# Small routing tables, padding rows and one image's residual rows done at other expert steps

**Profile.** How to read it: one execution, slowest core, us unless ns; L and a number is a source line. 1 busy time by engine, 2 the same in 40 slices (tenths; PEclk the granted TensorE clock), 3 DMA queues, 4 the chain that set the end, 5 groups by cost and what they waited for, 6 DMA issues and landing times. The chain is left out here.

```text
span 1186.3 us, 24662 instructions
## 1 busy us (share of the span) xinstructions
PE 1136.0 (96%) x8066; PEld 1057.7 (89%) x8067; DVE 777.0 (65%) x1876; ACT 553.6 (47%) x1002; POOL 255.5 (22%) x313
## 2 busy tenths in 40 slices
PE   6999999999999999999999988999899999999995
PEld 5898899988998988998988987999899999999994
DVE  5666466785475776467764679577877667766662
ACT  3442343543343532444532447776676445554542
POOL 3010000110140100231100513236423232323231
PEclk9999999999999999999999999999999999999998
DMA  5001000020010020110100451358675254245338
GB/s 173 1 1 36 1 1 1 2 72 1 17 61 2 1 72 1 39 38 1 36 1 1 140 187 25 59 127 234 192 200 128 50 129 116 57 120 127 55 60 288
DMA packets 70631, 84.65 MB, mean 71 GB/s; under 512 B 11664, under 2 KB 62096, under 8 KB 70544
## 3 DMA queue, kind: packets, MB, share of 16 engines
q1 hardware_dynamic: 57104, 66.22, 17.8%
q0 software_dynamic: 13440, 17.32, 8.0%
HBM read 55.31 MB, written 29.25 MB: 71 GB/s over the span
## 5 line engine op out<-in xcount | busy, mean ns | idle before, releaser
L1716 PE MATMUL ps<-w2s,hs 128*128 128x256 f32 x1728 | 251.6, 280 | 17.3 <-DVE hs L1682 16.5
L1716 PE MATMUL ps<-xt,w1s 128*128 128x256 f32 x1746 | 256.7, 283 | 2.5 <-issue 2.4
L1716 PEld LDWEIGHTS ps<-w2s,hs 128*128 128x128 f32 x1728 | 222.3, 189 | 22.7 <-DVE hs L1682 14.4
L1716 PEld LDWEIGHTS ps<-xt,w1s 128*128 128x128 f32 x1746 | 225.8, 189 | 3.3 <-issue 3.2
L1034 ACT ACTIVATE h<-ps,b1t 128x256 f32<-128x256 f32 x288 | 136.5, 477 | 125.5 <-PE ps L1716 70.9
L773 POOL DMA_INDIRECT acc_rows<-y_w,now_s x72 | 119.0, 1652 | 167.6 <-ACT y_w L1052 106.1
L1680 DVE CAST hs<-h 128x256 fp32r<-128x256 f32 x288 | 88.0, 306 | 95.3 <-ACT h L1034 54.5
L1682 DVE TENSOR_TENSOR hs<-h,hs 128x256 fp32r<-128x256 f32 x288 | 123.6, 429 | 9.9
L1716 PE MATMUL ps<-xs,wh 128*128 128x512 f32 x384 | 121.4, 397 | 1.7 <-issue 1.7
L1716 PEld LDWEIGHTS ps<-vk,pr 128*128 128x128 f32 x768 | 95.9, 190 | 4.7 <-DVE pr L1536 2.5
L1716 PE MATMUL ps<-vk,pr 128*128 128x256 f32 x768 | 97.1, 282 | 1.8 <-DVE pr L1536 1.8
(11 more groups left out here) (248 smaller groups left out, 1721.2 us busy)
## 6 DMA issues: line engine op xcount, KB each, us to landing
w1r<-in_w SPq DMA_DIRECT2D x13, 1024.0 KB
w2r<-in_w SPq DMA_DIRECT2D x13, 1024.0 KB
xg<-sorted_rows SPq DMA_DIRECT2D x38, 272.0 KB
b2t<-in_b SPq DMA_DIRECT2D x37, 128.0 KB
xn<-in_x SPq DMA_DIRECT2D x4, 1024.0 KB, 5.0
acc_rows<-r_out SPq DMA_DIRECT2D x4, 1024.0 KB, 5.0
rows<-acc_rows SPq DMA_DIRECT2D x8, 512.0 KB, 5.3
out_tokens<-cols_out SPq DMA_DIRECT2D x8, 512.0 KB, 5.5
```

What stands on the lines that cost most here:

```text
L1716: ins = t.matmul(out, left[l], right[r], start=first and n == 0, stop=last and n == 2, **more)
```

**Old kernel.**

| | before |
|---|---|
| median of 3 runs | 1186.88 us (1186.76 to 1188.88) |
| the profiled execution: time, span | 1187.99 us, 1186.3 us |
| granted TensorE clock, mean | 0.992 |
| PE busy | 1136.0 us, 96% |
| DVE busy | 777.0 us, 65% |
| ACT busy | 553.6 us, 47% |
| POOL busy | 255.5 us, 22% |
| DMA moved | 84.65 MB, 71 GB/s over the span |

**Computes.**

```python
x = conv_attention(x)            # group norm, q/k/v by 1x1 convolutions, softmax, output product, + normed x
t = tokens(x)                    # 4 images of 1024 tokens, 256 wide
t = t + attention(layernorm(t))  # residual MLPs on q, k, v; softmax over the queries axis; output product
t = t + moe(layernorm(t))        # the part below
x = from_tokens(t)

def moe(x):                      # 8 experts, each token goes to 2 of them
    xf = (layernorm(x) * g + b).reshape(4096, 256)
    w, idx = top_k(softmax(xf @ gate_w), 2)
    for e in range(8):
        y = gelu(xf @ w1[e] + b1[e]) @ w2[e] + b2[e]     # 256 -> 1024 -> 256
        out += combine[:, e:e + 1] * y                   # zero where e was not chosen
    return x + out
```

**Modification.** The tables for the later steps are built at other chunks, the padding rows are written in other portions, the last image's residual rows go out two steps later, and in the last image DVE makes the low parts of the first weight pieces ahead of `max2` instead of behind it.

```diff
-        TABLE_AT = {(5, 2): 0, (5, 4): 1, (5, 6): 2, (9, 2): 3}
+        TABLE_AT = {(5, 2): 0, (5, 6): 1, (6, 3): 2, (10, 2): 3}
-        PADS_AT = {6: (0, 1), 7: (2, 3, 4), 9: (5, 6, 7, 8)}
-        ROWS_OUT_AT = 8
+        PADS_AT = {6: (0, 1), 7: (2, 3), 8: (4, 5), 9: (6, 7, 8)}
+        ROWS_OUT_AT = 10
@@ vector, image(), the loop over the row tiles
                         values2(i)
                         lo2(i)
+                    if last:
+                        for piece in EARLY.get(i, ()):
+                            w_piece(0, 0, 0, piece)
                     if i + 2 < NT:
                         max2(i + 2)
                     if last:
                         if i == 0:
                             table_a1()
                         if i == 1:
                             table_a2()
-                        for piece in EARLY.get(i, ()):
-                            w_piece(0, 0, 0, piece)
```

**Effect.** The kernel needs nearly the same time, 0.49% less.

The kernel after takes 1181.35 us, the median of 6 runs (1178.76 to 1184.77). In the same rounds the kernel before took 1188.16 us (1186.76 to 1189.88). The ratio is 0.9951, with a 95% interval of 0.9937 to 0.9966, so 5.8 us (4.0 to 7.5) were gained. The execution that was profiled is the slowest of the six, 1184.77 us: its trace shows where time goes, but not the usual sum. Of all executions of this case one, of 6001 us, lies far outside the rest; it belongs to the kernel with two tables moved alone, whose ratio leaves it out.

What follows compares the result with a forecast made beforehand. TensorE, busy 96% of the span, was taken to bound the expert steps, losing time in gaps. Credits of 0.9 + 0.3 + 0.6 + 1.3 + 1.2 = 4.3 us gave 1182.6 us, range 1178.5 to 1186.6.

Steps and rivals of the forecast that it cites:

- the four sources named: Gains credited: last image 0.9 and 0.3 us, `table_b3` 0.6, `table_old` 1.3, DMA traffic 1.2 us.
- Weight pieces ahead of the last `max2`: Last image: pieces fit DVE's idle time before `max2`, credited 0.9 us, plus 0.3 us for matmuls at a lower clock.
- `table_b3` out of step 5: Expert step 5: the table left a 0.90 us TensorE gap because DVE was late; moving it was credited 0.6 us.
- the premise that DVE has slack in step 6: Step 6 splits no weights, so DVE can build `table_b3` there; the move was credited 0.6 us.
- `table_old` from step 9 to step 10: Expert steps: the table left a 1.81 us gap where DVE also splits weights; moving it was credited 1.3 us.
- the premise that DVE has slack in step 10: Step 10 splits no weights, so DVE can build `table_old` there; the move was credited 1.3 us.
- Pads and residual rows: Steps 7 and 8: fewer pad writes and moved rows relieve late instruction arrival, credited 1.2 us net.
- a stall in step 7: Mid-product, DMA share 1.0: 39 missing matmuls, 4.2 us, taken for instructions that arrive late.
- The way to slower: Step 7 stall stays, rows meet weights at step 10 for another 4.2 us: about 1189 us; slower had chance 0.10.

**Why the prediction was right, with terms that were not.**

The forecast was 4.3 us less; 5.8 us (4.0 to 7.5) were measured. The sign and the size are right, but two of the four sources named are not there, and the largest was missed. That the sums lie so close is luck: 2.5 of the 4.3 us were credited to two sources that showed no gain, and a move credited with 0.6 us gave 6.4.

**Main cause.** Moving `table_b2` and `table_b3` alone made the kernel 0.54% faster (0.38 to 0.69%), 6.4 us, as much as the whole change. In its trace steps 5 to 8 take 50.1 us together, each counted from the transposes in its chunk 1; with the tables in place they take 55.9 us where only the weight pieces moved, and 54.9 us where only the pads and residual rows moved. Of this 1.3 us show in steps 5 and 6, which took 24.87 instead of 26.14 us.

The rest comes from a race at the end of step 7. Two transfers go out there, in five of the eleven kernels less than 0.7 us apart: GpSimd's scatter of step 6 (the indirect DMA that adds the results of that step into `acc_rows`), and SP's load of the weights of step 10 (2 MB). A scatter that is issued ahead of the weights lands 3.1 to 3.8 us later (five traces), one issued behind their start 6.2 to 6.8 us later (six). On its landing hang the note of the rows, the next gather, and behind that in SP's queue the biases of step 9, for which TensorE waits. In the two traces with the tables moved and the scatter first, the wait is 1.7 and 2.0 us, and the granted clock is 1.00 in the 5 us behind it. In the four with the scatter second, and biases and row sends as in the kernel before, it is 4.2 to 5.6 us, and the granted clock is 0.50 to 0.66 in the 5 us behind it.

The tables change the odds of this race. The scatter of step 5 starts 3.8 us behind the transposes of step 6 in all eleven traces, and GpSimd's row sends fill the time from its landing to the scatter of step 6. The weights start 10.5 to 11.4 us behind the transposes of step 7, in all but the kernel before. So the 2.2 us by which step 5 became shorter move both, but the 0.9 us by which step 6 grew hold only the weights back. With the row sends as before, the scatter was issued 10.6 to 11.9 us behind the transposes of step 7 with the tables moved, and 11.9 to 12.2 us behind them with the tables in place. The two ranges touch: with the tables moved the scatter was first in two traces, where the six row sends took 7.9 and 8.1 us, and second in two, where they took 8.7.

Two runs test it from either side. With no table moved, but one row tile sent earlier so that the scatter was ahead of the weights, the kernel was 0.35% faster (0.20 to 0.49%), 4.2 us. With both tables moved, but one tile more in front of the scatter, so that it was behind the weights, TensorE waited 7.12 us and only 0.15% of the 0.54% was left. That an earlier scatter gives the time is shown by this. Neither run changes the order alone, since the scatter is also issued about 2.7 us earlier or later by itself; that the order adds 3 us to this is read from the landings in the eleven traces.

The Trainium skill, page "DMA: Bandwidth & Descriptors", section "Issuing engines are not separate DMA queues", says that DMAs started by different engines run on the same 16 DMA engines and interleave. The traces agree: GpSimd's scatter lands 3 us later when SP's weights are under way. How the DMA engines share their time is not seen in them.

**Weight pieces ahead of the last `max2`, forecast 1.2 us with the clock: right.** Alone they gave 0.13% (0.03 to 0.23%), 1.5 us, and the wait fell by 1.20 us.

**`table_b3` out of step 5, forecast 0.6 us: right place, size wrong.** In step 6 it leaves 0.69 us of its gap, so the premise that DVE has slack in step 6, as it splits no weights there, was too kind. But the forecast looked only at the gap itself. Step 5 became 2.2 us shorter, since the wait of 0.44 us behind `table_b2` went too and TensorE's busy time in it fell by 0.8 us, and the forecast missed what the shift would start earlier: 6.4 us for the two tables.

**`table_old` from step 9 to step 10, forecast 1.3 us: not found.** The two tables without it gave 0.9946, with `table_old` moved as well it was 0.9964; the intervals overlap, and no gain from it shows. In step 10 a gap of 0.91 us takes the place of the 1.81 us in step 9. Step 10 took 12.8 to 13.7 us with `table_old` in it, against 11.6 us in the kernel before, so that it gives back what step 9 gains: together they took 25.9 to 26.6 us in the three kernels with `table_old` moved, 26.1 us before, and 25.6 us with a row tile sent earlier and `table_old` in step 9. The step that failed is the premise that DVE has slack in step 10.

**Pads and residual rows, forecast 1.2 us: wrong.** Alone they measured 1.0009 (1.0000 to 1.0018), and the change without them 0.9942 against 0.9951 with them, with intervals that overlap. The step that failed was to take a stall in step 7, put at 4.2 us, for issue and in the middle of a product, as lasting and as due to this traffic. None of the ten other profiled executions shows it, and eight of those have the pads and rows where they were. It belonged to one execution, whose step 7 took 16.4 us, against 11.6 in the ten others. Why it arose there is not known; that instructions came late was only argued.

**The way to slower, a second stall at step 10 from the residual rows, did not occur:** step 10 took 13.0 us in the kernel after, 12.8 us with the tables alone and no rows there.

What stays open is how often each order occurs in the kernels before and after. Of the kernel after only one execution was profiled, the slowest, with the scatter behind the weights; its six times, 1178.76 to 1184.77 us, are spread wide enough for both orders. In the one profiled execution of the kernel before the scatter was ahead, but there the stall in step 7 had delayed the weights to 15.9 us behind its transposes; that it is usually behind is taken from three kernels with the tables and row sends in place.

**What to carry to other kernels.**

When work is moved between the steps of a pipelined loop, look beyond the gap it leaves: list the DMAs that two engines issue within a microsecond or two of each other near the move, and what waits for each landing, because a small shift can swap their order and be worth several times the gap. Here it was 6.4 us for two moves of which one was credited with 0.6. A stall found in one profiled execution is worth a sum only if another execution shows it as well. And in a queue that works in order, a small transfer that is needed soon should not stand behind one that waits for another engine; but putting it first only moves the wait if it has a wait of its own, as fetching the biases first did: step 8 lost its wait and the time stayed (1.0000).

**What the hardware did that was not expected.**

The same wait of 1.81 us in front of the same 24 matmuls, at the end of the last image, was followed by 3.0 to 3.1 us of matmuls in five executions, at a granted clock of 1.00, and by 4.2 to 4.4 us in three, at 0.65 to 0.68. So the clock does not fall to its lower level each time. Behind the wait of 0.61 us it stayed at 1.00 in three executions of three. Behind 4.19 us it fell: 0.50 of full speed over the next 5 us.
